# Gram products four samples wide in three PSUM banks, the sums of squares one step later, in a DLRM tower

## Chip, core and metric

The kernel runs on one NeuronCore of one Trainium2 chip, in float32 throughout. The metric is the device time of one execution in microseconds; for the kernel before it is the median of three runs. A traced execution stands beside it, and every duration below is from that one. The trace names the engines PE (TensorE matmul), PEld (TensorE weight load), DVE (VectorE), ACT (ScalarE), POOL (GpSimd) and SP (the queue that starts plain DMAs).

## The reference, cut to what matters

```python
e = stack([tbl_f[ids[:, f]] for f in range(26)], axis=1)      # 2048 x 26 x 64, gathered rows
x = layer_norm(dense @ Wd.T, gd, bd)                          # 2048 x 128
y = layer_norm(einsum('bnd,ed->bne', e, Ws), gs, bs)          # norm over 128
y = layer_norm(einsum('bne,pn->bep', y, Wsi), gsi, bsi)       # norm over the 32 mixes
T = concatenate([x[:, None, :], swapaxes(y, 1, 2)], axis=1)   # 2048 x 33 x 128
Z = einsum('bnd,bmd->bnm', T, T)                              # Gram matrix of each sample
z = layer_norm(Z[:, TRIL_I, TRIL_J] @ Wl.T, gl, bl)[:, :384]
h = relu(concatenate([z, dense], 1) @ W_top1 + b_top1)
h = relu(h @ W_top2 + b_top2)
return h @ W_top3
```

## The kernel before

The batch of 2048 samples is cut into 16 units of 128 samples, and a unit into 4 chunks of 32, so 64 chunks pass through a pipeline. The order of the work is written out by hand: each engine has its own loop over the same numbered steps (`for s in range(STEPS)`), and in step `s` it does each stage for the chunk that lies a fixed lag behind, by constants such as `TURN_AT = 1` and `PROD_AT = 3`. Nothing else ties the engines together than the semaphores that the stages wait for. Eight steps make up a super-unit of 256 samples, and the work that comes once in a unit or super-unit is spread over them.

**POOL** (line 314) does nothing but start the gathers: 26 in a unit, each with 128 table rows of 64 floats, into a ring of three unit buffers `emb`. A chunk has 8 gathers in the first quarter of a unit and 6 in the others. Four of them start once the chunk two before has been transposed (`turned`), the rest once the first round of products of the chunk four before is done (`z_done`).

**A chunk's way.** `turn` (L382) transposes the gathered rows through `bank_t`, and ACT copies them out (`rows_out`, L644). `gram` (L391) gives what DVE needs to find each row's variance (L932 to L942); with a square root on ACT (L649) DVE scales the rows in place (`scale_e`, L948 and L951). One step later `mix` (L405) multiplies by the mixing weights into `bank_u`, ACT copies that to `us` (`mixed_out`, L654), and `project` (L416) fills the two `bank_y`. DVE adds a bias into `tt` (`add_bias`, L963), ACT squares (`squares`, L662), and DVE sums the squares at the end of the same step (`sum_s`, L970). In the next step ACT takes the root (`root_s`, L667), DVE inverts it and scales `tt` (`scale_t`, L976 and L980), and TensorE forms the **products** (L430): the Gram blocks.

**The products.** `tt` holds the samples in groups of `WIDE = 2`, the two interleaved element by element. One matmul takes a group's 64 columns of y as the stationary side and 68 columns (x, a column of ones, and y, for both samples) as the moving side, and writes 64 partitions; the 32x34 blocks of a sample with itself are used, those of two different samples are not. Groups alternate between the lower and the upper 64 PSUM partitions. The 16 groups of a chunk are done in two rounds of eight, round 0 in `bank_z` and round 1 in `bank_t`, each ended by one `z_done`. Each float32 matmul stands as two MATMUL and two LDWEIGHTS records. ACT copies each round to `zbig` (`products_out`, L675, 272 elements per partition, the last index runs over four groups) and signals `zc_ok`. The next step's `turn` waits for that, since it writes `bank_t`; the next `scale_t` waits too, since its 32 scale factors stand at the end of `bank_z`.

**Behind the products**, once per unit, twelve DMAs on SP move `zbig` to `zs` (L356), ACT lays them out (L682), and `flat` (L442) multiplies by the weights of the Gram entries, followed by a norm, a transpose and, once per super-unit, the dense layers (`top1` L465, `top2` L526, `top3` L533). The dense input's own branch (L544 to L556) fills column 0 of `tt` and of `zbig`.

Within a step TensorE's order is turn, mix, gram, project, products, top1, flat, top2, dense branch, turn_z, top3. ACT's is rows_out, root_s, mixed_out, the rarer stages, root_e, products_out, squares. DVE's is scale_t, times_e and reduce_e, add_bias, scale_e, sum_s.

Of the kernel before, what the change touches and what calls it, by code (L numbers as in the profile page):

```python
# [44 lines left out]
NU = B // UNIT  # L45
# [6 lines left out]
ZC = PR + 2  # L52
# [9 lines left out]
GROUPS = ((0, 4), (4, 7), (7, 10), (10, 13))  # L62
PIECES = ((0, 2), (2, 4), (4, 6))
HALVES = ((0, 2), (2, 4)), ((4, 6), (6, 7)), ((7, 9), (9, 10)), ((10, 12), (12, 13))
WIDE = 2
TILE = PR * WIDE
ROUNDS = ((0, 4), (4, 8))
NR = len(ROUNDS)


# [12 lines left out]
    return out  # L83


TURN_AT, GRAM_AT, SCALE_AT, MIX_AT, PROJ_AT, CHAIN_AT, PROD_AT, ZOUT_AT = 1, 1, 1, 2, 2, 2, 3, 3
XCOL_AT, SUMCOL_AT, MOVE_AT, FLAT_AT, TURNZ_AT, GAINZ_AT = 2, 3, 6, 8, 11, 12
TOP1_AT, TOP2_AT, TOP3_AT = (17, 18, 19), 23, 24
LAST = NSUP - 1
TAIL = 8 * LAST + 7  # L90
LAST1_AT, LAST2_AT, LAST3_AT = (TAIL + 6, TAIL + 7), (TAIL + 7, TAIL + 8), (TAIL + 8, TAIL + 9)
RELU1_AT, RELU2_AT = (TAIL + 7, TAIL + 8), (TAIL + 8, TAIL + 9)
STEPS = TAIL + 11


def chunk(s, lag):

    c = s - lag
    return (c // 4, c % 4) if 0 <= c < 4 * NU else None
# [8 lines left out]
def sup(s, lag):  # L108

    c = s - lag  # L110
    return c // 8 if c >= 0 and c % 8 == 0 and c // 8 < NSUP else None


def x_of(s, part):
    if s == part:
        return 0
    i = sup(s, part - 4)
    return i if i else None


def top1_of(s, part):
    if s == TAIL + (3, 3, 4)[part]:
        return LAST - 1
    j = sup(s, TOP1_AT[part])
    return j if j is not None and j < LAST - 1 else None


def top2_of(s):
    if s == TAIL + 5:
        return LAST - 1  # L130
    j = sup(s, TOP2_AT)
    return j if j is not None and j < LAST - 1 else None


def top3_of(s):
    if s == TAIL + 6:
        return LAST - 1
    j = sup(s, TOP3_AT)
    return j if j is not None and j < LAST - 1 else None
# [8 lines left out]

def flat_of(s):
    if s > TAIL:  # L150
        return {TAIL + 1: (NU - 2, (0,)), TAIL + 2: (NU - 2, (1, 2)), TAIL + 5: (NU - 1, (0, 1, 2))}.get(s)
    for piece in range(3):
        u = unit(s, FLAT_AT + piece)
        if u is not None:
            return u, (piece,)
    return None


def turn_z_of(s):
    if s > TAIL:  # L160
        return {TAIL + 3: NU - 2, TAIL + 6: NU - 1}.get(s)
    return unit(s, TURNZ_AT)


def gains_z_of(s):
    if s > TAIL + 1:
        return {TAIL + 5: NU - 2, TAIL + 7: NU - 1}.get(s)
    return unit(s, GAINZ_AT)


# [4 lines left out]
def dlrm(nc, x_in, out):  # L175
    with ExitStack() as ctx:
# [58 lines left out]
        part = sb("part", [P, MAXD])  # L235
# [16 lines left out]
        bank_z = ps("bank_z")  # L252
# [31 lines left out]
        def after(eng, s, value):  # L284

            if value > 0:
                eng.wait_ge(s, value)
# [12 lines left out]
        @block.gpsimd  # L300
        def _(pool):
            pool.wait_ge(ids_ok, 1)
            for u in range(NU):
                e = u % EB
                for c in range(4):
                    after(pool, mixed, 4 * (u - EB) + min(c + 2, 4))
                    after(pool, turned, 4 * u + c - 1)
                    for part, (t0, t1) in enumerate(HALVES[c]):
                        if part == 1:
                            after(pool, z_done, NR * (4 * u + c - 4) + 1)  # L310
                        for t in range(t0, t1):
                            for a in range(2):
                                col = 2 * TILES * u + 2 * t + a
                                pool.indirect_dma_start(  # L314
                                    emb[:, e, t, D * a:D * a + D], None, x_in["tables"],
                                    bass.IndirectOffsetOnAxis(ap=ids[:, col:col + 1], axis=0),
                                ).then_inc(emb_in[e][c], 16)
# [50 lines left out]
        def _(pe):  # L368
# [7 lines left out]
            def turn(u, k):  # L376
                e, (t0, t1) = u % EB, GROUPS[k]
                pe.wait_ge(emb_in[e][k], 16 * 2 * (t1 - t0) * (u // EB + 1))
                after(pe, embt_ok, 4 * u + k)
                after(pe, zc_ok, NR * (4 * u + k - 2))  # L380
                for t in range(t0, t1):
                    mm = pe.transpose(bank_t[:, P * (t - t0):P * (t - t0) + P], emb[:, e, t, :], eye[:, :])  # L382
                mm.then_inc(turned, 1)
# [11 lines left out]
            def mix(u, h):  # L395
                e = u % EB
                pieces = mix_pieces(h)
                if u == 0 and h == 0:
                    pe.wait_ge(pre_v, 9)
                pe.wait_ge(scaled, 4 * u + h + 1)  # L400
                after(pe, u_ok, 4 * u + h)
                for c, (t, lo, cnt) in enumerate(pieces):
                    o = PR * (lo - GRP * h)
                    w0 = PR * (lo - first_sample(t))
                    mm = pe.matmul(  # L405
                        bank_u[:, o:o + PR * cnt], emb[:, e, t, :],
                        mix_w[:, t, :, :].rearrange("p s v -> p (s v)")[:, w0:w0 + PR * cnt],
                        start=(c == 0), stop=(c == len(pieces) - 1), skip_group_check=True)
                mm.then_inc(mixed, 1)
# [9 lines left out]
            def products(u, h, i):  # L419
                if i == 0:  # L420
                    pe.wait_ge(t_ok, 4 * u + h + 1)
                    pe.wait_ge(xcol_ok, u + 1)
                after(pe, zc_ok, NR * (4 * u + h))
                o_bank = (bank_z, bank_t)[i]
                g0, g1 = ROUNDS[i]
                for g in range(g0, g1):
                    for q in range(4 // WIDE):
                        o = ZC * WIDE * (g - g0)
                        some = tt[:, u % 2, 4 // WIDE * (8 * h + g) + q, :, :].rearrange("p c w -> p (c w)")
                        mm = pe.matmul(o_bank[TILE * q:TILE * q + TILE, o:o + ZC * WIDE],  # L430
                                       some[:, C0 * WIDE:ZC * WIDE], some, start=True, stop=True)
                mm.then_inc(z_done, 1)
# [141 lines left out]
            for s in range(STEPS):  # L574
# [11 lines left out]
                    project(*c)  # L586
                pd = chunk(s, PROD_AT)
                if pd:
                    products(*pd, 0)
                    products(*pd, 1)  # L590
                for piece in range(3):
                    j = top1_of(s, piece)
                    if j is not None:
# [5 lines left out]
                j = top2_of(s)  # L599
                if j is not None:  # L600
                    top2(j)
                if s == TAIL + 5:
                    open_last()
                i = x_of(s, 0)
                if i is not None:
# [25 lines left out]
        def _(act):  # L631
# [38 lines left out]
            def products_out(u, h, i):  # L670
                act.wait_ge(z_done, NR * (4 * u + h) + i + 1)
                if h == 0 and i == 0:
                    after(act, zs_in[u % 2], 12 * 16 * (u // 2))
                g0, g1 = ROUNDS[i]
                act.copy(zbig[:, u % 2, :, C0:CZ, 8 * h + g0:8 * h + g1],  # L675
                         (bank_z, bank_t)[i][:, 0:ZC * WIDE * (g1 - g0)].rearrange("p (g c w) -> p w c g", c=ZC, w=WIDE)
                         ).then_inc(zc_ok, 1)

            def z_rows(u):
# [112 lines left out]
            for s in range(STEPS):  # L792
                c = chunk(s, GRAM_AT)
                if c:
                    rows_out(*c)
                c = chunk(s - 1, CHAIN_AT)
                if c:
                    root_s(*c)
                c = chunk(s, PROJ_AT)
                if c:  # L800
                    mixed_out(*c)
                u = unit(s - 2, MOVE_AT)
                if u is not None:
                    z_rows(u)
# [18 lines left out]
                a = half_of(s, RELU2_AT)  # L823
                if a is not None:
                    last_relu2(a)
                if s == TAIL + 10:
                    last_store()
                i = x_of(s - 1, 1)
                if i is not None:
# [11 lines left out]
                if se:  # L841
                    root_e(*se)
                if pd:
                    products_out(*pd, 0)
                    products_out(*pd, 1)
                if pj:
                    squares(*pj, 0)
                    squares(*pj, 1)
# [12 lines left out]
        def _(dve):  # L861
# [153 lines left out]
                                  ALU.subtract, ALU.mult).then_inc(zn_ok, 1)  # L1015

            for s in range(STEPS):
                c = chunk(s - 1, CHAIN_AT)
                if c:
                    scale_t(*c)  # L1020
                late(s)
                u = turn_z_of(s)
                if u is not None:
                    stats_h(u)
                i = x_of(s, 1)
                if i is not None:
                    stats_x(i)
                pj, se = chunk(s, CHAIN_AT), chunk(s, SCALE_AT)
                if se:
                    times_e(*se)  # L1030
                    reduce_e(*se)
                if u is not None:
                    norm_h(u)
                if i is not None:
                    norm_x(i)
                if pj:
                    add_bias(*pj)
                if se:
                    scale_e(*se)
                if pj:  # L1040
                    sum_s(*pj)


def order():
# [99 lines left out]
```

## Time and profile before

| what | value |
|---|---|
| median of 3 runs | 749.22 us (747.25 to 753.62) |
| profiled execution, its own time | 745.51 us |
| its span | 743.7 us |
| PE busy | 581.6 us (78%), 4327 matmul records |
| DVE busy | 440.1 us (59%) |
| ACT busy | 333.8 us (45%) |
| POOL busy | 393.4 us (53%), 416 gathers |
| mean DMA rate | 40 GB/s |

The span is the traced part, and 1.8 us of the profiled execution lie around it. A busy PE is not a PE at its peak: starts of matmuls are recorded, their ends are modelled. In the views, "idle before" is the time in which an engine stood still ahead of an instruction, with what ended it: "issue" means that nothing in the trace explains it, and "remote" that a semaphore's change ended it which the trace pins on no instruction near by. A timeline row merges instructions of one kind that follow each other: start, length, engine, line, what it writes and reads, count, and in brackets the idle time ahead.

### The profile page before, as it was taken

Reading aid. Unit: us, or ns where it says so; the run is one execution under the profiler, and the core shown is the slowest. Engines: PE = TensorE matmul, PEld = TensorE weight load, DVE = VectorE, ACT = ScalarE, POOL = GpSimd, SP = SyncE. Lnnn points to the kernel's source line nnn. Section 1 sums busy time; section 2 is a strip of 40 time slices with the busy share of each in tenths; the row PEclk is TensorE's granted clock in tenths of the full one; section 3 lists DMA queues with packets and bytes.
Section 4 is the critical chain, followed back from the end, with each engine's and each line's share of the span. In section 5 each row is a group of like instructions: output and inputs, shape, how many; then the busy total and the mean of one; then the engine's idle time right before and its main releaser. Section 6 shows DMA issues by size and latency. Waiting matters only on the chain.

```text
span 743.7 us, 11685 instructions
## 1 busy us (share of the span) xinstructions
PE 581.6 (78%) x4327; PEld 406.3 (55%) x4327; DVE 440.1 (59%) x806; ACT 333.8 (45%) x731; POOL 393.4 (53%) x420
## 2 busy tenths in 40 slices
PE   1557786977888789887987789778878879878888
PEld 1335454645555556645565566545556556646567
DVE  4388666775577456474655745656555756567600
ACT  1244443555354454544444554444535544555413
POOL 6665665666566555556555655565656655562000
PEclk9979898899999889999899999999999989999999
DMA  7610111111111201112011111112111111111000
GB/s 247 241 24 21 42 23 42 23 35 30 20 41 24 54 19 33 28 27 52 17 41 20 35 44 21 40 22 56 22 32 29 31 33 22 39 24 31 4 19 1
DMA packets 28152, 29.89 MB, mean 40 GB/s; under 512 B 9784, under 2 KB 20544, under 8 KB 27712
## 3 DMA queue, kind: packets, MB, share of 16 engines
q0 software_dynamic: 13312, 13.66, 8.9%
q1 hardware_dynamic: 14456, 15.29, 6.5%
q8 instruction: 35, 0.57, 0.3%
q10 hardware_dynamic: 328, 0.20, 0.1%
q14 instruction: 21, 0.17, 0.1%
HBM read 23.01 MB, written 0.01 MB: 31 GB/s over the span
## 4 chain that ended last, share of the span: by engine, by line
PE 38%; issue 19%; ACT 17%; DVE 13%; another core or an unknown queue 11%; DMA 1%; SPq 1%; ACTq 0%
ACT sq L662 8%; PE bank_t L430 6%; PE bank_h L442 5%; PE bank_y L416 5%; PE bank_u L405 4%; PE bank_m L465 4%; PE bank_m L526 4%; PE bank_z L430 4%; DVE tt L980 3%; PE bank_g L391 3%; DVE ssum L970 2%; ACT zbig L675 2%; PE bank_t L382 1%; DVE bank_z L976 1%
## 5 line engine op out<-in xcount | busy, mean ns | idle before, releaser
L314 POOL DMA_INDIRECT emb<-in_tables,ids x416 | 393.2, 945 | 282.3 <-issue 105.5
L970 DVE TENSOR_REDUCE ssum<-sq 128x32 f32<-128x1024 f32 x64 | 78.1, 1220 | 143.0 <-ACT sq L662 125.5
L662 ACT ACTIVATE sq<-tt 128x512 f32<-128x512 f32 x128 | 129.5, 1118 | 3.5 <-DVE tt L963 2.4
L442 PE MATMUL bank_h<-wz,zr 128*128 128x512 f32 x192 | 99.4, 635 | 6.9 <-issue 4.3
L416 PE MATMUL bank_y<-us,proj 64*128 64x512 f32 x256 | 80.2, 707 | 27.7 <-issue 15.3
L405 PE MATMUL bank_u<-mix_w,emb 128*128 128x192 f32 (+4 forms) x512 | 90.3, 323 | 7.0 <-issue 4.5
L405 PEld LDWEIGHTS bank_u<-mix_w,emb 128*128 128x128 f32 x512 | 83.4, 206 | 10.8 <-issue 7.3
L391 PE MATMUL bank_g<-gram_w,embt 128*128 128x128 f32 x416 | 66.3, 302 | 25.9 <-ACT embt L644 19.1
L963 DVE TENSOR_TENSOR tt<-bank_y,biasc 128x512 f32<-128x512 f32 x128 | 82.0, 682 | 7.4 <-remote 6.6
L980 DVE TENSOR_TENSOR tt<-tt,bank_z 128x1024 f32<-128x1024 f32 x64 | 78.1, 1221 | 2.2
L391 PEld LDWEIGHTS bank_g<-gram_w,embt 128*128 128x128 f32 x416 | 56.5, 207 | 32.2 <-ACT embt L644 22.1
L430 PE MATMUL bank_t<-tt 128*64 128x68 f32 x1024 | 54.2, 234 | 23.3 <-issue 23.1
L430 PEld LDWEIGHTS bank_z<-tt 128*64 128x64 f32 x1024 | 38.2, 145 | 60.7 <-issue 31.3
L649 ACT ACTIVATE std<-var 128x8 f32<-128x8 f32 (+1 forms) x64 | 13.4, 209 | 121.6 <-DVE var L942 60.9
L932 DVE TENSOR_TENSOR prod<-bank_g,emb 128x512 f32<-128x512 f32 (+1 forms) x64 | 37.0, 578 | 41.6 <-remote 34.6
L675 ACT COPY zbig<-bank_z 128x272 f32<-128x272 f32 x64 | 24.5, 382 | 81.5 <-remote 53.8
L382 PE MATMUL bank_t<-eye,emb 128*128 128x128 f32 x208 | 36.8, 294 | 27.5 <-ACT zbig L675 14.7
L430 PEld LDWEIGHTS bank_t<-tt 128*64 128x64 f32 x1024 | 43.3, 146 | 27.2 <-issue 27.1
L644 ACT COPY embt<-bank_t 128x512 f32<-128x512 f32 (+1 forms) x64 | 33.0, 516 | 55.2 <-PE bank_t L382 26.5
L442 PEld LDWEIGHTS bank_h<-wz,zr 128*128 128x128 f32 x192 | 35.1, 197 | 39.6 <-issue 36.6
L976 DVE RECIPROCAL bank_z<-sstd 128x32 f32<-128x32 f32 x64 | 23.1, 361 | 53.0 <-ACT sstd L667 40.8
L382 PEld LDWEIGHTS bank_t<-eye,emb 128*128 128x128 f32 x208 | 26.3, 150 | 46.5 <-issue 42.5
(121 smaller groups left out, 679.9 us busy)
## 6 DMA issues: line engine op xcount, KB each, us to landing
emb<-in_tables,ids POOLq DMA_INDIRECT x416
zs<-zbig SPq DMA_DIRECT2D x62, 40.5 KB
zs<-zbig SPq DMA_DIRECT2D x62, 36.0 KB
dense<-in_dense SPq DMA_DIRECT2D x8, 256.0 KB
wfull<-in_wfull SPq DMA_DIRECT2D x1, 2048.0 KB
wz<-in_wrows SPq DMA_DIRECT2D x1, 1536.0 KB
w<-in_w SPq DMA_DIRECT2D x1, 1280.0 KB
zs<-zbig SPq DMA_DIRECT2D x62, 16.5 KB
```

The source lines that it names most:

```text
L314: pool.indirect_dma_start(emb[:, e, t, D * a:D * a + D], None, x_in["tables"], bass.IndirectOffsetOnAxis(ap=ids[:, col:col + 1], axis=0),) ...
L382: mm = pe.transpose(bank_t[:, P * (t - t0):P * (t - t0) + P], emb[:, e, t, :], eye[:, :])
L391: mm = pe.matmul(bank_g[:, o:o + P], embt[:, k % 2, o:o + P], gram_w[:, :], start=True, stop=True)
L405: mm = pe.matmul(bank_u[:, o:o + PR * cnt], emb[:, e, t, :], mix_w[:, t, :, :].rearrange("p s v -> p (s v)")[:, w0:w0 + PR * cnt], start=( ...
L416: mm = pe.matmul(bank_y[a][:, :], proj[q, :], us[q, h % 2, :], start=True, stop=True)
L430: mm = pe.matmul(o_bank[TILE * q:TILE * q + TILE, o:o + ZC * WIDE], some[:, C0 * WIDE:ZC * WIDE], some, start=True, stop=True)
L442: mm = pe.matmul(bank_h[:, :], zr[:, s, :], wz[:, s, :], start=(s == 0), stop=(s == SLOTS - 1))
L662: A(sq[:, GRP * a:GRP * a + GRP, :].rearrange("p (q w) v -> p q v w", w=WIDE), tt[:, u % 2, q0:q0 + n, C0:ZC, :], ACT.Square).then_inc(sq_ ...
L675: act.copy(zbig[:, u % 2, :, C0:CZ, 8 * h + g0:8 * h + g1], (bank_z, bank_t)[i][:, 0:ZC * WIDE * (g1 - g0)].rearrange("p (g c w) -> p w c ...
L963: TT(tt[:, u % 2, q0:q0 + n, C0:ZC, :], bank_y[a][:, :].rearrange("p (q w v) -> p q v w", w=WIDE, v=PR), biasc[:, :].unsqueeze(1).unsqueez ...
L970: dve.tensor_reduce(ssum[:, h % 2, :], sq[:, :, :], AX.X, ALU.add).then_inc(ssum_ok, 1)
L980: TT(y, y, srs.rearrange("p (q w) -> p q w", w=WIDE).unsqueeze(2).broadcast_to([P, n, PR, WIDE]), ALU.mult).then_inc(t_ok, 1)
```

## The change

`WIDE` becomes 4, so a group has four samples. A product matmul takes 128 columns as the stationary side and 136 as the moving side and fills all 128 partitions; a chunk has 8 of them in place of 16. A group takes 136 of a bank's 512 columns, so the chunk needs three rounds: three groups in `bank_z`, three in `bank_t`, two in `bank_u`. ACT copies 408, 408 and 272 elements per partition, with runs of three, three and two. `mix`, which writes `bank_u`, gets a wait for these copies, and the wait of `turn` covers all three rounds. `place_sum_x` becomes one copy in place of two.

The sums of squares move from the end of a step to the next one: DVE's order becomes scale_t, sum_s, times_e and reduce_e, add_bias, scale_e, with scale_t two steps behind add_bias. ACT copies `us` ahead of root_s. The products and every later stage come one step later, and the chunk numbers in POOL's wait and in those of `turn` go down by one, so they name products of the same step as before.

```diff
-WIDE = 2
+WIDE = 4
-ROUNDS = ((0, 4), (4, 8))
+ROUNDS = ((0, 3), (3, 6), (6, 8))
-TURN_AT, ..., PROJ_AT, CHAIN_AT, PROD_AT, ZOUT_AT = 1, 1, 1, 2, 2, 2, 3, 3
-XCOL_AT, SUMCOL_AT, MOVE_AT, FLAT_AT, TURNZ_AT, GAINZ_AT = 2, 3, 6, 8, 11, 12
-TOP1_AT, TOP2_AT, TOP3_AT = (17, 18, 19), 23, 24
+TURN_AT, ..., PROJ_AT, CHAIN_AT, PROD_AT, ZOUT_AT = 1, 1, 1, 2, 2, 2, 4, 4
+XCOL_AT, SUMCOL_AT, MOVE_AT, FLAT_AT, TURNZ_AT, GAINZ_AT = 3, 4, 7, 9, 12, 13
+TOP1_AT, TOP2_AT, TOP3_AT = (18, 19, 20), 24, 25
...
-STEPS = TAIL + 11
+STEPS = TAIL + 12
...
# POOL, between the gathers of a chunk
-after(pool, z_done, NR * (4 * u + c - 4) + 1)
+after(pool, z_done, NR * (4 * u + c - 5) + 1)
# turn
-after(pe, zc_ok, NR * (4 * u + k - 2))
+after(pe, zc_ok, NR * (4 * u + k - 3))
# mix
+after(pe, zc_ok, NR * (4 * u + h - 2))
# products, products_out
-(bank_z, bank_t)[i]
+(bank_z, bank_t, bank_u)[i]
# ACT's loop
-c = chunk(s - 1, CHAIN_AT)
-if c:
-    root_s(*c)
 c = chunk(s, PROJ_AT)
 if c:
     mixed_out(*c)
+c = chunk(s - 1, CHAIN_AT)
+if c:
+    root_s(*c)
# DVE's loop
+c = chunk(s - 2, CHAIN_AT)
+if c:
+    scale_t(*c)
 c = chunk(s - 1, CHAIN_AT)
 if c:
-    scale_t(*c)
+    sum_s(*c)
 late(s)
...
 if se:
     scale_e(*se)
-if pj:
-    sum_s(*pj)
```

The steps at the end of the kernel, which are placed by `TAIL`, all move by one.

## Rows read from the trace of the kernel before

**Rows 1.** The page: busy time, share and instructions of each engine.
```profile
PE 581.6 (78%) x4327; PEld 406.3 (55%) x4327; DVE 440.1 (59%) x806; ACT 333.8 (45%) x731; POOL 393.4 (53%) x420
```

**Rows 2.** Waits: engine, line, what it waited for: us, times, longest.
```profile
DVE ssum L970 <- ACT sq L662: 125.5, 53, 6.3
...
POOL emb L314 <- remote: 56.0, 32, 2.3
POOL emb L314 <- PE bank_t L382: 51.6, 23, 4.2
POOL emb L314 <- PE bank_t L430: 45.3, 24, 3.2
...
PEld bank_z L430 <- issue: 31.3, 32, 1.5
PEld bank_z L430 <- DVE tt L980: 29.4, 32, 2.8
...
PE bank_t L430 <- issue: 23.1, 36, 1.4
```

**Rows 3.** The gathers' line: duration min/median/max, first and last start.
```profile
L314 POOL DMA_INDIRECT emb<-in_tables,ids x416: 938/944/1200, 4.1 to 675.1; - x139
```

**Rows 4.** Timeline of one light step.
```profile
314.95 0.94 POOL L314 DMA_INDIRECT emb<-in_tables,ids  x1 [0.70 <-PE bank_t L382]
...
317.74 0.69 PE L430 MATMUL bank_z<-tt 128*64 128x68 f32 x16
...
318.26 0.64 PE L430 MATMUL bank_t<-tt 128*64 128x68 f32 x16
...
318.70 0.94 POOL L314 DMA_INDIRECT emb<-in_tables,ids  x1 [0.30 <-issue]
...
320.94 0.39 ACT L675 COPY zbig<-bank_z 128x272 f32<-128x272 f32 x1 [0.83 <-remote]
321.18 0.94 POOL L314 DMA_INDIRECT emb<-in_tables,ids  x1 [1.53 <-remote]
321.23 0.39 ACT L675 COPY zbig<-bank_t 128x272 f32<-128x272 f32 x1
...
321.76 0.52 PE L382 MATMUL bank_t<-eye,emb 128*128 128x128 f32 x3 [0.52 <-ACT zbig L675]
...
323.67 0.94 POOL L314 DMA_INDIRECT emb<-in_tables,ids  x1 [0.30 <-issue]
```

**Rows 5.** Timeline of a step whose products come early.
```profile
436.19 0.83 PE L391 MATMUL bank_g<-gram_w,embt 128*128 128x128 f32 x6
...
438.09 0.69 PE L430 MATMUL bank_z<-tt 128*64 128x68 f32 x16
...
439.77 0.94 POOL L314 DMA_INDIRECT emb<-in_tables,ids  x1 [0.30 <-issue]
...
441.75 0.39 ACT L675 COPY zbig<-bank_z 128x272 f32<-128x272 f32 x1 [2.16 <-remote]
441.99 0.94 POOL L314 DMA_INDIRECT emb<-in_tables,ids  x1 [1.27 <-remote]
```

**Rows 6.** Timeline behind the last gather.
```profile
695.47 0.69 PE L430 MATMUL bank_z<-tt 128*64 128x68 f32 x16
...
696.21 0.39 ACT L675 COPY zbig<-bank_z 128x272 f32<-128x272 f32 x1 [1.71 <-PE bank_z L430]
```

**Rows 7.** Timeline, ACT alone, of a step with its two copies far apart.
```profile
198.53 0.39 ACT L675 COPY zbig<-bank_z 128x272 f32<-128x272 f32 x1 [1.17 <-PE bank_t L430]
202.87 0.39 ACT L675 COPY zbig<-bank_t 128x272 f32<-128x272 f32 x1 [3.95 <-remote]
```

**Rows 8.** Groups by line: busy us, mean ns of one, idle before.
```profile
L662 ACT ACTIVATE sq<-tt 128x512 f32<-128x512 f32 x128 | 129.5, 1118 | 3.5 <-DVE tt L963 2.4 <-issue 1.0
...
L654 ACT COPY us<-bank_u 128x512 f32<-128x512 f32 x64 | 36.8, 575 | 16.6 <-remote 8.9 <-PE bank_u L405 6.2 <-issue 1.3
...
L675 ACT COPY zbig<-bank_t 128x272 f32<-128x272 f32 x64 | 25.0, 390 | 22.8 <-remote 22.0 <-PE bank_t L430 0.7
```

More of the change, by code:

```diff
@@ L83, in mix_pieces @@
     return out
-TURN_AT, GRAM_AT, SCALE_AT, MIX_AT, PROJ_AT, CHAIN_AT, PROD_AT, ZOUT_AT = 1, 1, 1, 2, 2, 2, 3, 3
-XCOL_AT, SUMCOL_AT, MOVE_AT, FLAT_AT, TURNZ_AT, GAINZ_AT = 2, 3, 6, 8, 11, 12
-TOP1_AT, TOP2_AT, TOP3_AT = (17, 18, 19), 23, 24
+TURN_AT, GRAM_AT, SCALE_AT, MIX_AT, PROJ_AT, CHAIN_AT, PROD_AT, ZOUT_AT = 1, 1, 1, 2, 2, 2, 4, 4
+XCOL_AT, SUMCOL_AT, MOVE_AT, FLAT_AT, TURNZ_AT, GAINZ_AT = 3, 4, 7, 9, 12, 13
+TOP1_AT, TOP2_AT, TOP3_AT = (18, 19, 20), 24, 25
 LAST = NSUP - 1
 TAIL = 8 * LAST + 7
-LAST1_AT, LAST2_AT, LAST3_AT = (TAIL + 6, TAIL + 7), (TAIL + 7, TAIL + 8), (TAIL + 8, TAIL + 9)
-RELU1_AT, RELU2_AT = (TAIL + 7, TAIL + 8), (TAIL + 8, TAIL + 9)
-STEPS = TAIL + 11
+LAST1_AT, LAST2_AT, LAST3_AT = (TAIL + 7, TAIL + 8), (TAIL + 8, TAIL + 9), (TAIL + 9, TAIL + 10)
+RELU1_AT, RELU2_AT = (TAIL + 8, TAIL + 9), (TAIL + 9, TAIL + 10)
+STEPS = TAIL + 12
 def chunk(s, lag):
@@ L116, in x_of @@
         return 0
-    i = sup(s, part - 4)
+    i = sup(s, part - 3)
     return i if i else None
 def top1_of(s, part):
-    if s == TAIL + (3, 3, 4)[part]:
+    if s == TAIL + (4, 4, 5)[part]:
         return LAST - 1
@@ L128, in top2_of @@
 def top2_of(s):
-    if s == TAIL + 5:
+    if s == TAIL + 6:
         return LAST - 1
@@ L135, in top3_of @@
 def top3_of(s):
-    if s == TAIL + 6:
+    if s == TAIL + 7:
         return LAST - 1
@@ L150, in flat_of @@
     if s > TAIL:
-        return {TAIL + 1: (NU - 2, (0,)), TAIL + 2: (NU - 2, (1, 2)), TAIL + 5: (NU - 1, (0, 1, 2))}.get(s)
+        return {TAIL + 2: (NU - 2, (0,)), TAIL + 3: (NU - 2, (1, 2)), TAIL + 6: (NU - 1, (0, 1, 2))}.get(s)
     for piece in range(3):
@@ L159, in turn_z_of @@
 def turn_z_of(s):
-    if s > TAIL:
-        return {TAIL + 3: NU - 2, TAIL + 6: NU - 1}.get(s)
+    if s > TAIL + 1:
+        return {TAIL + 4: NU - 2, TAIL + 7: NU - 1}.get(s)
     return unit(s, TURNZ_AT)
 def gains_z_of(s):
-    if s > TAIL + 1:
-        return {TAIL + 5: NU - 2, TAIL + 7: NU - 1}.get(s)
+    if s > TAIL + 2:
+        return {TAIL + 6: NU - 2, TAIL + 8: NU - 1}.get(s)
     return unit(s, GAINZ_AT)
@@ L423, in products @@
                 after(pe, zc_ok, NR * (4 * u + h))
-                o_bank = (bank_z, bank_t)[i]
+                o_bank = (bank_z, bank_t, bank_u)[i]
                 g0, g1 = ROUNDS[i]
@@ L588, in _ @@
                 if pd:
-                    products(*pd, 0)
-                    products(*pd, 1)
+                    for i in range(NR):
+                        products(*pd, i)
                 for piece in range(3):
@@ L601, in _ @@
                     top2(j)
-                if s == TAIL + 5:
+                if s == TAIL + 6:
                     open_last()
@@ L675, in products_out @@
                 act.copy(zbig[:, u % 2, :, C0:CZ, 8 * h + g0:8 * h + g1],
-                         (bank_z, bank_t)[i][:, 0:ZC * WIDE * (g1 - g0)].rearrange("p (g c w) -> p w c g", c=ZC, w=WIDE)
+                         (bank_z, bank_t, bank_u)[i][:, 0:ZC * WIDE * (g1 - g0)].rearrange("p (g c w) -> p w c g", c=ZC, w=WIDE)
                          ).then_inc(zc_ok, 1)
@@ L795, in _ @@
                     rows_out(*c)
+                c = chunk(s, PROJ_AT)
+                if c:
+                    mixed_out(*c)
                 c = chunk(s - 1, CHAIN_AT)
@@ L798, in _ @@
                     root_s(*c)
-                c = chunk(s, PROJ_AT)
-                if c:
-                    mixed_out(*c)
                 u = unit(s - 2, MOVE_AT)
@@ L825, in _ @@
                     last_relu2(a)
-                if s == TAIL + 10:
+                if s == TAIL + 11:
                     last_store()
@@ L843, in _ @@
                 if pd:
-                    products_out(*pd, 0)
-                    products_out(*pd, 1)
+                    for i in range(NR):
+                        products_out(*pd, i)
                 if pj:
```

## The prediction

> **What bounds the kernel now.** I read the page first: no engine is busy all the time, and TensorE's 78% is a modelled figure [rows 1]. The waits come next [rows 2]. The largest is DVE's sum of squares waiting for ACT's squares, 125.5 us: squares, sum, root, inverse and scaling run in series ahead of the products, in every step. But a wait is worth only what its stage's last arrival is worth, so I went to the gathers. They start at 4.1 us, and the last of the 416 starts at 675.1 [rows 3]. Within a burst they start 1.25 us apart (three spacings from 314.95 to 318.70, [rows 4]). So 415 spacings are 519 us of the 671, and POOL's waits make the other 152. Of these, the waits for products come to 56.0 + 45.3 = 101.3 us in 56 times, and those for the transposes to 51.6 us in 23 [rows 2]. POOL is never far behind or ahead: what sets the pace until 675 us is its loop of four gathers, a wait for the products, two or four gathers, a wait for the next transpose.
>
> A light step shows the loop closed [rows 4]. Four gathers start from 314.95 to 318.70. The products' last record ends at 318.90, yet ACT's copy starts only at 320.94 and the next gather at 321.18, both released by the products. The two gathers then run back to back into the next burst at 323.67: a period of 8.72 us with no other gap than that wait. The release does not follow the products' end. In a step whose products start at 438.09, they end near 439.25 and the release comes at 441.75, 1.98 us after the fourth gather's start at 439.77 [rows 5]; in the light step it was 2.24 us after it. Behind the last gather, ACT's copy starts 0.74 us after the round's first matmul [rows 6]. I read this as a **hold**: what TensorE finishes while a burst of gathers flies is told to the others when the burst has landed. Why that is so the trace does not say. The consequence is that taking DVE's chain away from the products buys little in a light step, because the products already end before the hold does.
>
> **The change part by part.**
>
> *The chain leaves the path.* Now sum_s and root_s for a chunk run in the step before its scale_t, so the products wait for project alone. DVE still does the same 64 reduces and scalings. TensorE's weight loads stand still 31.3 + 29.4 = 60.7 us ahead of the products, 0.95 a step [rows 2], and this goes. What is late next in a light step is the hold. Products that come early were released 1.98 us after the fourth gather, those of the light step 2.24, and POOL's idle time was 1.27 against 1.53 and, over the 56 waits, 1.81 on average. If all came down to 1.27 it would be 56 x 0.54 = 30 us; the other end is nothing. I take half, **-15 us**.
>
> *The products.* Sixteen narrow matmul records, the two column halves side by side, take 0.52 us from round to round, so a chunk takes 1.04 us (317.74 to 318.26, [rows 4]). A record of 128 stationary and 128 moving columns takes between 0.83/6 = 0.138 us and, without the last one's modelled end of some 0.27, 0.56/5 = 0.112 [rows 5]. For 136 columns and 16 records that is 1.9 to 2.35 us; I take 1.9, since the records follow each other without a gap, so 0.86 us a step and 55 us in all are added to TensorE. In light steps they lie under the hold: project's end leaves the products over two microseconds before the release. Against them stand the 60.7 us above and the stalls within the products, 23.1 us in 36 times [rows 2], which I put down to too many records in flight while nothing is told; half as many records should end most of them. TensorE's balance is 55 - 60.7 - 23.1 = -29 us. It counts only where the next transpose is late, which is where POOL waits for it (51.6 us in 23 times). I take two thirds, **-20 us**; the ends are -52 and, if the stalls stay and the early start is worth nothing, +55 x 23/64 = +20.
>
> *The copies.* An ACT copy of 272 elements takes 390 ns, one of 512 takes 575 [rows 8], 0.77 ns for an element more; copies in a row follow each other 0.28 us apart (320.94 to 321.23, [rows 4]). So 408, 408 and 272 elements take 0.39 + 0.39 + 0.39 = 1.17 us in place of 0.67, 0.5 us later for the transpose and for squares. In the light step the transpose ends at 322.28, a burst can start 0.7 us behind it, and POOL was busy until 323.67 anyway: a slack of 0.69. So I cost the copies at **0**; if the slack is gone, 0.5 x 64 = +32. That is the step's narrowest cover, and there is one sign against it: squares, which writes single elements 32 apart, takes 1118 ns where a straight copy of as many elements takes 575 [rows 8]. The Trainium skill ("SBUF — State Buffer", Specifications) has SBUF in lines of 16 bytes, with a penalty for each access that crosses to a new line; the old copies write aligned runs of four floats, the new second round writes runs of three that straddle a line. From the two rows, 384 lines more cost 543 ns, 1.4 ns a line; the second round touches 272 lines where 102 would do, so by that rule the copies would take 0.24 us more, the slack would be overdrawn by about 0.05 and the sum would rise by some 3 us; without it, by nothing.
>
> *Other edits.* DVE's and ACT's passes over `tt` keep their element counts and change the innermost run from two to four; no row shows the new shapes. I bound squares between the copy's 575 ns and as much above 1118 as that is below it, and take 1118. `us` copied ahead of root_s helps project, and `place_sum_x` saves a copy off the path. The move DMAs keep number and size, and on SP only later loads queue behind them. The new wait in `mix` is for copies that `turn`, just ahead in TensorE's queue, has waited for already, so nothing new queues behind it. POOL's wait names products of the same step.
>
> *One step more.* Behind the last gather the products of the last chunk come a step later, but there the engines run on data alone, and each has its chain in front of it either way: between -2 and one such step of 7 us; **+2 us**.
>
> *Splits.* In one step round 0 was told in time and round 1 not: the copies start 4.34 us apart, where 0.28 is normal [rows 7]. POOL, released early, runs its six gathers without a gap, and round 1 comes only when all six have landed: 6.25 us of spacings, 2.4 to the release, about 2 to the next burst, 10.7 in place of 8.5, so 2.2 us each. Five such steps are in the trace, all but two of them with early products, and now all products are early, with a third round to be left behind. I add six, **+13 us**; the ends are 0 and the second rival.
>
> The **sum** is -15 - 20 + 0 + 2 + 13 = -20 us. On the profiled execution's 745.5 us that gives 725.5; this execution lies 3.7 us under the median of 749.2, so on the median it is **729 us**.
>
> **The rivals.**
>
> *Wider products make TensorE the bound, and nothing is won.* For it: 581.6 us busy already, 55 us of matmul and up to 32 us of copies added. Against it: the light step's TensorE waits for the copies. If the relief ends at the stalls (-23) and a third of the copies and of the products lands on the path (+11 +18), with -15, +2 and +13 as above, it is +6: **755**, at best 742.
>
> *The split becomes the rule: slower.* It is one mechanism, the early release of round 0 while rounds 1 and 2 are held behind POOL's second burst. For it: the early products, and the fact that POOL waits for round 0 alone. Against it: most steps with early products did not split, the one of [rows 5] among them. With 30 more splits in place of six, it is -33 + 30 x 2.2 = +33: **782**. It decides from 15 more splits on, where 33 us are used up.
>
> *The hold follows TensorE's records, not the gathers.* Half the records would then mean half the hold. For it: products are the densest records. Against it: rows 5, where an early end brought no early release. It would take about 1 us from each of the 56 waits, and the relief would come whole: -56 - 29 + 2 = -83, **666**.
>
> **How the numbers follow.** The forecast gets 0.50 (its own range is 708 to 745), the bound TensorE 0.17, the splits 0.23, the short hold 0.10. The range of 700 to 768 takes in the forecast, the first rival and the milder half of the splits; left out are the short hold and splits by the dozen, about 0.2. Within 1% (about what a measurement of this kernel can tell from no change) means 742 to 757. Faster: 0.45 of the forecast and 0.10, so 0.55. Same: 0.05 and 0.12 of the first rival, and 0.02 of mild splits, so 0.19. Slower: 0.05 and 0.21, so 0.26.
>
> **What the profile after would show.** Right: DVE's wait for squares is gone or off the chain, the products start about 3.5 us after the transpose, the first copy still about 2 us after the fourth gather, and POOL's wait for the transposes is roughly halved. The stalls within the products are rare if I have their cause. Wrong: a first copy that follows the products' end at once (the hold was theirs), POOL's waits for the transposes grown (TensorE or the copies bound), or many steps whose copies start 4 us apart (splits). The copies' own durations settle the question of runs of three: 0.49 us for 408 elements, or 0.7.

## The result, and the profile after

The changed kernel is **slower**: 767.86 us median against 753.76 (ten runs each), ratio 1.0185, 95% interval 1.0139 to 1.023: clear of no change, and near 2%. The forecast was faster, 729 us on a base of 749.2; its range of 700 to 768 just takes the time in, on the other side of the base. The profiled execution takes 769.02 us, its span is 767.2. Two experiments' traces are of executions slower than their medians, e9's (748.3 us, a slow state) and e14's (740.1 us against 730.2), so their spans are not read.

The page of the changed kernel, busy time by engine, answers to [rows 1]:

```profile
PE 609.9 (80%) x3303; PEld 457.5 (60%) x3303; DVE 442.9 (58%) x806; ACT 376.1 (49%) x779; POOL 394.7 (51%) x420
```

TensorE has 28 us more to do in 1024 fewer records, ACT 42 us more. The waits of the changed kernel (us, times, longest) answer to [rows 2]:

```profile
POOL emb L314 <- PE bank_t L382: 99.9, 32, 7.3
...
PEld bank_z L431 <- issue: 56.3, 62, 1.5
...
POOL emb L314 <- remote: 43.3, 13, 3.7
POOL emb L314 <- PE bank_u L406: 31.3, 14, 2.4
...
DVE ssum L971 <- ACT sq L663: 10.4, 43, 0.3
...
POOL emb L314 <- PE bank_z L431: 9.8, 6, 5.8
```

DVE's wait for the squares is gone, 125.5 us to 10.4. POOL's waits for the products are nearly gone too, and its waits for the transposes have doubled. The third row that was to go, the weight loads standing still ahead of the products, has stayed: 56.3 us. The gathers' line, against [rows 3], ends 19.4 us later:

```profile
L314 POOL DMA_INDIRECT emb<-in_tables,ids x416: 938/944/1279, 4.3 to 694.5; - x139
```

One place shows the new pattern. This is POOL's timeline of the changed kernel (start, length, what it does, idle time ahead and what ended it) over two steps:

```profile
215.83 0.94 POOL L314 DMA_INDIRECT emb<-in_tables,ids  x1 [2.30 <-PE bank_t L382]
...
219.57 0.94 POOL L314 DMA_INDIRECT emb<-in_tables,ids  x1 [0.30 <-issue]
220.82 0.95 POOL L314 DMA_INDIRECT emb<-in_tables,ids  x1 [0.30 <-PE bank_u L431]
...
224.56 0.95 POOL L314 DMA_INDIRECT emb<-in_tables,ids  x1 [0.30 <-issue]
229.05 0.94 POOL L314 DMA_INDIRECT emb<-in_tables,ids  x1 [3.54 <-remote]
```

ACT's timeline of the same stretch:

```profile
218.86 0.50 ACT L676 COPY zbig<-bank_z 128x408 f32<-128x408 f32 x1 [0.41 <-PE bank_z L431]
219.55 0.63 ACT L676 COPY zbig<-bank_t 128x408 f32<-128x408 f32 x1 [0.19 <-issue]
220.81 0.40 ACT L676 COPY zbig<-bank_u 128x272 f32<-128x272 f32 x1 [0.62 <-PE bank_u L431]
...
228.31 0.48 ACT L645 COPY embt<-bank_t 128x384 f32<-128x384 f32 x1 [5.08 <-remote]
...
234.20 0.50 ACT L676 COPY zbig<-bank_z 128x408 f32<-128x408 f32 x1 [2.07 <-issue]
236.63 0.63 ACT L676 COPY zbig<-bank_t 128x408 f32<-128x408 f32 x1 [1.94 <-PE bank_u L431]
238.05 0.39 ACT L676 COPY zbig<-bank_u 128x272 f32<-128x272 f32 x1 [0.79 <-remote]
```

And TensorE's:

```profile
217.86 0.96 PE L431 MATMUL bank_z<-tt 128*128 128x136 f32 x6
...
223.69 0.49 PE L382 MATMUL bank_t<-eye,emb 128*128 128x128 f32 x3
```

Round 0 ends at 218.82 and ACT copies it at 218.86. In [rows 4] and [rows 5] the copy came about 2 us after the fourth gather; here it comes 0.71 us before that gather starts. POOL, released so early, starts its fifth to eighth gathers without a gap. The next transpose's matmuls end at 224.18, yet ACT may read it only at 228.31 and POOL goes on at 229.05: 3.75 us after the eighth gather's start, the transpose is told. In the step behind it the three copies lie 3.85 us apart from first to last. From transpose to transpose (ends at 215.05, 224.18 and 240.80) that step takes 16.6 us, the one before it 9.1.

The pattern over all 64 steps is worked out from the traces below. "Late" counts steps whose first copy starts over 1.2 us after its round's last matmul (16 of the 59 in the kernel before stood behind other work of ACT; by the semaphore's own changes in the trace 54 first rounds were told over 1.2 us late there), "apart" those whose last copy starts over 1.5 us after the first. POOL's gaps beyond its 1.25 us spacing are split by what it waits for there.

```
kernel                          us   late  apart  products  transposes
before                       753.8     59      6        85          66
changed                      767.9      1     56        13         157
e1 wide only                 794.3     14     52         9         181
e2 shift only                774.6     51      9        93          86
e3 changed, last round       730.8     30     28        96          39
e5 before, last round        736.7     60      3       105          38
e6 wide only, last round     731.5     38     16       100          35
e7 shift only, last round    766.3     57      2       113          60
e9 shift, half the matmuls   746.5     10     31        21         130
e13 changed, fewer products  740.6     16      8        43          99
e14 the same, last round     730.2     17     12        74          67
```

### The profile page after: what moved, and what is told of

Read it like the earlier page. It is cut to its first block, busy times and chain, and to the rows that moved or that the text cites. A ratio compares the mean times of both kernels' runs of the same rounds, so it can differ in the third digit from the quotient of the medians.

```text
span 767.2 us, 9685 instructions
## 1 busy us (share of the span) xinstructions
PE 609.9 (80%) x3303; PEld 457.5 (60%) x3303; DVE 442.9 (58%) x806; ACT 376.1 (49%) x779; POOL 394.7 (51%) x420
## 4 chain that ended last, share of the span: by engine, by line
PE 52%; ACT 19%; another core or an unknown queue 16%; issue 8%; DVE 3%; ACTq 1%; DMA 1%; SPq 1%; DVEq 0%
ACT sq L663 10%; PE bank_y L417 9%; PE bank_g L391 8%; PE bank_u L431 7%; PE bank_z L431 7%; PE bank_t L431 5%; PE bank_m L466 4%; PE bank_u L406 4%; ACT zbig L676 3%; PE bank_h L443 3%; ACT embt L645 2%; PE bank_m L527 1%; PE bank_t L382 1%; DMA prod<-in_wsi 1%
## 5 line engine op out<-in xcount | busy, mean ns | idle before, releaser
L391 PE MATMUL bank_g<-gram_w,embt 128*128 128x128 f32 x416 | 72.3, 320 | 73.3 <-ACT embt L645 71.4
L391 PEld LDWEIGHTS bank_g<-gram_w,embt 128*128 128x128 f32 x416 | 60.8, 221 | 81.6 <-ACT embt L645 79.7
L977 DVE RECIPROCAL bank_z<-sstd 128x32 f32<-128x32 f32 x64 | 23.1, 360 | 138.1 <-ACT zbig L676 72.6
L406 PE MATMUL bank_u<-mix_w,emb 128*128 128x192 f32 (+4 forms) x512 | 87.0, 316 | 9.9 <-issue 9.4
L443 PE MATMUL bank_h<-wz,zr 128*128 128x512 f32 x192 | 89.8, 592 | 2.1 <-ACT zt L728 2.1
L417 PE MATMUL bank_y<-us,proj 64*128 64x512 f32 x256 | 84.2, 739 | 6.9 <-issue 6.3
L431 PEld LDWEIGHTS bank_z<-tt 128*128 128x128 f32 x384 | 54.7, 209 | 57.2 <-issue 56.3
L971 DVE TENSOR_REDUCE ssum<-sq 128x32 f32<-128x1024 f32 x64 | 78.0, 1219 | 14.9 <-ACT sq L663 10.4
L676 ACT COPY zbig<-bank_t 128x408 f32<-128x408 f32 x64 | 40.1, 627 | 66.6 <-PE bank_u L431 34.7
L431 PE MATMUL bank_z<-tt 128*128 128x136 f32 x384 | 68.2, 319 | 0.0
L431 PE MATMUL bank_t<-tt 128*128 128x136 f32 x384 | 58.0, 289 | 0.0
L431 PEld LDWEIGHTS bank_t<-tt 128*128 128x128 f32 x384 | 52.9, 202 | 0.0
```

What stands on the lines that cost most here:

```text
L391: mm = pe.matmul(bank_g[:, o:o + P], embt[:, k % 2, o:o + P], gram_w[:, :], start=True, stop=True)
L406: mm = pe.matmul(bank_u[:, o:o + PR * cnt], emb[:, e, t, :], mix_w[:, t, :, :].rearrange("p s v -> p (s v)")[:, w0:w0 + PR * cnt], start=( ...
L417: mm = pe.matmul(bank_y[a][:, :], proj[q, :], us[q, h % 2, :], start=True, stop=True)
L443: mm = pe.matmul(bank_h[:, :], zr[:, s, :], wz[:, s, :], start=(s == 0), stop=(s == SLOTS - 1))
L676: act.copy(zbig[:, u % 2, :, C0:CZ, 8 * h + g0:8 * h + g1], (bank_z, bank_t, bank_u)[i][:, 0:ZC * WIDE * (g1 - g0)].rearrange("p (g c w) - ...
L971: dve.tensor_reduce(ssum[:, h % 2, :], sq[:, :, :], AX.X, ALU.add).then_inc(ssum_ok, 1)
```

## The experiments

Each ratio is to the kernel before in runs on the same chip, with its 95% interval. There were four chips, on which the kernel before took 749.5 to 754.4 us, so across them it is the ratios that are compared.

**One part alone (e1, e2).** e1 is the kernel before with the wide products in three rounds:

```diff
-WIDE = 2
-ROUNDS = ((0, 4), (4, 8))
+WIDE = 4
+ROUNDS = ((0, 3), (3, 6), (6, 8))
# mix
+after(pe, zc_ok, NR * (4 * u + h - 1))
# products, products_out
-(bank_z, bank_t)[i]
+(bank_z, bank_t, bank_u)[i]
...
```

> Theory S (early release): with the first round of products told before the gathers of a burst have landed, POOL runs the whole burst of six or eight without a gap, and what TensorE finishes meanwhile (rounds 1 and 2, the next transpose) is told only when the burst is down. Theory T (work): the 128 x 136 matmuls on TensorE and the third copy on ACT are themselves on the path. Here the products are wide and in three rounds, but the sum of squares stays in front of them, so they start as late as before. S: no early release, 745 to 765 us, POOL's waits for the products still near 90 us. T: at least as slow as the changed kernel, 768 us or more, since the chain's relief is missing as well.

794.32 us, 1.054 (1.0459 to 1.0621). The time is T's, and a miss for S as I put it: the products start as late as before, and yet the first round is told early and POOL's waits for products vanish (9 us). The early release comes with the wide products, not with the early start. That the work alone does not make the 794 us, e6 below shows. The changed kernel, which has the shift besides, takes 26 us less.

e2 is the changed kernel with `WIDE` and `ROUNDS` as before:

```diff
-WIDE = 4
-ROUNDS = ((0, 3), (3, 6), (6, 8))
+WIDE = 2
+ROUNDS = ((0, 4), (4, 8))
```

> The chain is shifted one step, but the products stay two samples wide in two rounds. S: the products come early, POOL's waits for the products fall under 30 us and its waits for the transposes rise over 100 us, and the kernel is slower than before, 757 to 775 us. T: only the relief is left, 725 to 740 us.

774.56 us, 1.0261 (1.0165 to 1.0356): slower, as S had it, but not by its way: POOL's gaps for the products are 93 us, not under 30. Early narrow products are still told late, as a timeline of this kernel shows:

```profile
328.96 0.69 PE L431 MATMUL bank_z<-tt 128*64 128x68 f32 x16
...
330.45 0.94 POOL L314 DMA_INDIRECT emb<-in_tables,ids  x1 [0.30 <-issue]
...
332.49 0.39 ACT L676 COPY zbig<-bank_z 128x272 f32<-128x272 f32 x1 [1.96 <-remote]
332.73 0.94 POOL L314 DMA_INDIRECT emb<-in_tables,ids  x1 [1.33 <-remote]
332.77 0.39 ACT L676 COPY zbig<-bank_t 128x272 f32<-128x272 f32 x1
```

The products end near 330.1 and the copies start together at 332.49, 2.04 us after the fourth gather, as in [rows 5]. The stalls within the products grew from 23.1 us in 36 times to 41.7 in 55. So the shift brings nothing by itself, and costs with narrow products.

**POOL's release (e3, e4).** e3 is the changed kernel, with POOL waiting for the last round in place of the first:

```diff
-after(pool, z_done, NR * (4 * u + c - 5) + 1)
+after(pool, z_done, NR * (4 * u + c - 4))
```

> The changed kernel, with POOL's second part of a chunk released by the last round of products in place of the first. S: POOL stands still until all three rounds are told, the copies follow each other within 1.3 us, the steps that began with a late transpose (16 us) shorten, 735 to 755 us. T: TensorE and ACT have as much to do as before the edit and POOL starts later: 768 us or more.

730.79 us, 0.9684 (0.9609 to 0.976): one line turns 1.9% slower into 3.2% faster. POOL's waits in this kernel:

```profile
POOL emb L314 <- remote: 75.1, 32, 3.6
POOL emb L314 <- PE bank_u L431: 48.1, 29, 2.7
POOL emb L314 <- PE bank_t L382: 28.7, 14, 7.3
```

It waits for round 2 (bank_u L431) as it used to wait for round 0, and the waits for transposes fall under those of before.

e4 is the kernel before without that wait:

```diff
-after(pool, z_done, NR * (4 * u + c - 4) + 1)
```

> The kernel before, without POOL's wait for the products; its gathers then wait for the transposes alone. S: every burst runs through, the waits for the transposes take the place of the 101 us of waits for the products, and it is slower than before, 757 to 780 us. T: POOL is relieved and nothing is added to TensorE or ACT: 749 us or faster, down to 700.

851.66 us, 1.131 (1.1219 to 1.1401). POOL's waits for transposes come to 269.6 us in 60 times. That POOL starts gathers earlier makes the kernel slower, by far more than I expected.

**The release in the other kernels (e5, e6, e7).** The same one line in the kernel before, in e1 and in e2 (there, with the shift's lags, from `c - 5) + 1` to `c - 4)`):

```diff
-after(pool, z_done, NR * (4 * u + c - 4) + 1)
+after(pool, z_done, NR * (4 * u + c - 3))
```

> The kernel before, with POOL's wait moved from the first to the last of its two rounds, and nothing else. Theory S2 (the changed kernel loses because its first round is told to POOL while the last rounds are not): in the kernel before the two rounds are told together in 59 of 64 steps, so only the five split steps gain, at most 15 us: 735 to 755 us. Theory G (the later release is good for any of these kernels by itself): as much as in the changed kernel, 37 us, so about 715 us.

736.73 us, 0.9837 (0.9755 to 0.9919): in S2's range and far from G's 715. The later release is worth 13 us here and 37 us in the changed kernel. So the release decides whether the change costs anything: with the early one it costs 14 us, with the late one it is 6 us ahead (1.6% by the ratios, whose intervals just touch).

> Wide products in three rounds without the shift of the sum of squares, with POOL released by the last round. S2: the 794 us of the same kernel with the first round's release fall by 30 us or more, to 745 to 765 us, and stay above the 731 us of the shifted one, because the chain is still in front of the products. T (the work of the wide products and of three copies is on the path): 785 us or more.

731.48 us, 0.974 (0.9657 to 0.9822). It is 63 us under e1 and level with the shifted kernel's 731, where S2 had it behind: no gain from the shift shows here.

> The shift alone with narrow products in two rounds, POOL released by the last round. S2: narrow rounds are told together anyway, so it stays near its 775 us (760 to 780 us), and the wide products are what makes 731 us possible. T: without the wide products TensorE has less to do, 731 us or less.

766.3 us, 1.0219 (1.0136 to 1.0302), as S2 had it: narrow rounds are told together, so the line changes little.

**What delays the telling (e9).** e2 with half the matmuls, so that a part of the result is left out:

```diff
-for q in range(4 // WIDE):
+for q in range(4 // WIDE if u == 0 or g % 2 == 0 else 0):
```

> The shift alone with narrow products (775 us), with every second group of the products left out from the second unit on, so that a round has half the matmuls and as many records as a wide kernel's. Part of the computation is missing. Theory R (a round is told late because many TensorE records stand ahead of its signal): the first round is told early, POOL's waits for the products fall under 45 us, and the stalls within the products (41.7 us) vanish. Theory L (it is told late because the gathers are landing, however many records there are): the waits stay above 65 us.

746.52 us, 0.991 (0.9841 to 0.9979). Late steps fall from 51 to 10 and POOL's gaps for products from 93 to 21 us. The stalls within the products, first in e2, then here:

```profile
PE bank_t L431 <- issue: 41.7, 55, 2.3
...
PE bank_t L431 <- issue: 2.2, 4, 1.1
```

While gathers fly, half the matmuls are enough to have the first round told early, so theory L falls in its plain form. The run halves the records and the time that they take together and does not part the two; and the second round is still left behind (31 steps apart, POOL's gaps for the transposes up from 86 to 130 us).

Theory R in its plain form falls too, by the trace of e10 below: the kernel before with all its records, whose last gather starts at 121.6 us. Its stalls within the products are

```profile
PE bank_t L430 <- issue: 4.9, 7, 1.1
```

all seven ahead of 122 us, for 23.1 us in 36 times with gathers. Behind that, the semaphore's change stands in the trace 0.02 to 0.03 us after the round's last record in all 112 rounds, while in the kernel before it was 2.41 us at the median of the 60 first rounds told while gathers flew. In these runs a round is told late only when gathers are in flight, and then the number of matmuls ahead matters.

**Without gathers (e10, e11).** The later units work on rows already there:

```diff
-for u in range(NU):          # POOL's loop
+for u in range(EB):
-pe.wait_ge(emb_in[e][k], 16 * 2 * (t1 - t0) * (u // EB + 1))
+pe.wait_ge(emb_in[e][k], 16 * 2 * (t1 - t0))
```

> The kernel before without the gathers of the units after the third: the later units work on the rows that are in the three buffers. Its time is that of TensorE, ACT, DVE and SP with no gathers in flight. All theories: well under 749 us, 560 to 660 us; it is to be compared with the next run.

616.96 us (616.79 to 622.04).

> The changed kernel, likewise without the gathers of the units after the third. S2 (the change's loss comes from what POOL does with an early release): with no gathers it is faster than the run before it by 10 us or more, as the relief of the chain and the stalls was forecast. T (the work of wide products and three copies outweighs the relief): as slow as that run or slower.

633.19 us (629.07 to 635.11): 16 us slower, the added last step included. S2 missed and T was right: where no gathers set the pace, the added work costs. The pages, first of the kernel before without gathers, then of the changed one:

```profile
PE 527.8 (86%) x4327; PEld 381.6 (62%) x4327; DVE 437.2 (71%) x806; ACT 331.9 (54%) x731; POOL 74.6 (12%) x82
```

```profile
PE 568.4 (91%) x3303; PEld 434.3 (69%) x3303; DVE 439.7 (70%) x806; ACT 371.1 (59%) x779; POOL 76.1 (12%) x82
```

TensorE is busiest here by far, and has 40.6 us more to do.

**Work against release (e13, e14).** The changed kernel, and e3, without three of eight groups:

```diff
-for q in range(4 // WIDE):
+for q in range(4 // WIDE if u == 0 or g not in (2, 5, 7) else 0):
```

> The changed kernel with three of a chunk's eight groups of products left out from the second unit on (part of the computation is missing): 10 records a step in place of 16, some 0.7 us of TensorE's time a step, 46 us in all, about what the change added. T (the added work makes the loss): 745 us or less. S2 (the early release makes it): POOL still runs its bursts through, 755 us or more.

740.61 us, 0.9862 (0.9775 to 0.9949): T's side by the time. But the run does not keep the early release as it was: the copies lie apart in 8 steps in place of 56 and POOL's gaps for the products are 43 us in place of 13. It takes both away and does not part them.

> The same three groups left out, with POOL released by the last round. If TensorE's time is on the path there, up to 46 us under the 731 us of the full kernel: 685 to 710 us. If POOL's loop of gathers and releases is what sets the pace, 715 us or more.

730.24 us, 0.9706 (0.964 to 0.9772): nothing under e3's 730.79. Its TensorE row and that of e3 stand against each other:

```profile
PE 579.3 (78%) x2943; PEld 425.0 (58%) x2943; DVE 440.2 (60%) x806; ACT 367.9 (50%) x779; POOL 395.8 (54%) x420
```

```profile
PE 599.6 (82%) x3303; PEld 451.1 (62%) x3303; DVE 441.1 (60%) x806; ACT 369.6 (50%) x779; POOL 395.0 (54%) x420
```

360 records are gone, 41 us by the 0.115 us at which they follow each other (0.69 for six). Busy time falls by 20 us only; the granted clock is lower too, 0.914 to 0.934 over e14's executions against 0.941 to 0.962 over e3's, so part of the relief seems to be given back there. The 20 us that are left do not show in the time either. Leaving the groups out gives 27 us back, releasing POOL late 37, both 38: they are not two losses to be added. With a late release taking the work away gains nothing, which fits POOL's loop setting the pace. What the added work costs by itself under the early release is not shown.

**A better kernel (e8, e12, e15).** A unit's 26 gathers start in other portions, in e3, e6 and e5:

```diff
+BURSTS = ((0, 4), (4, 7)), ((7, 11), (11, 13)), ((13, 17), (17, 20)), ((20, 24), (24, 26))
-for part, (t0, t1) in enumerate(HALVES[c]):
+for part, (g0, g1) in enumerate(BURSTS[c]):
...
```

> The 731 us kernel (changed, POOL released by the last round), with a unit's 26 gathers given out as 7, 6, 7, 6 a step in place of 8, 6, 6, 6, so that no run of eight gathers is followed by a late transpose. If the run of eight is what makes each unit's long step (13.4 to 14.4 us against 9), 715 to 727 us; if that step's length comes from the layers at the end that TensorE does in it, 728 to 735 us.

722.02 us, 0.9637 (0.9562 to 0.9711): the lowest median of the kernels that do all the work. POOL's gaps for the transposes fall from 39 us in e3 to 18.

> Wide products without the shift, POOL released by the last round, the gathers given out as 7, 6, 7, 6. If the shift is worth nothing once POOL is released late, as 731 against 731 us says, this is as fast as the shifted one with even gathers (722 us): 715 to 728 us. If the even gathers need the early products, 728 to 735 us.

723.87 us, 0.9617 (0.9525 to 0.9709): no gain from the shift can be told.

> The kernel before (narrow products, no shift) with POOL released by the last round and the gathers given out as 7, 6, 7, 6. If the wide products are worth the 5 us that they were worth with uneven gathers (731 against 737), 726 to 732 us; if the best kernel owes them nothing, 719 to 725 us.

731.94 us, 0.9703 (0.9637 to 0.977): by the medians the wide products are worth 8 to 10 us of the best kernel, by the ratios 5 to 6. The intervals overlap, so a gain is likely and not shown.

## Why the prediction was wrong, step by step

- **What bounds the kernel.** POOL's loop, as said. The single line of POOL's wait gains 1.6% in e5 and 37 us in e3, e8's portions gain 9 us more, in e14 360 records less gain nothing, and without gathers (e10) 617 us are left of 753.
- **The hold.** I tied it to the burst alone: the first copy about 2 us after the fourth gather. With narrow products that stayed true (e2). With wide ones the first round is told at once: 1 late step in place of 59. This step failed. Gathers in flight are needed for the hold, as I had it (e10), but they are not enough: half the matmuls are told early too (e9).
- **The chain, -15 us.** DVE's wait went as forecast. The gain did not come under a late release (730.8 with the shift and 731.5 without it), and with narrow products the shift costs (766.3 against 736.7). Only with wide products and the early release it came, 767.9 against e1's 794.3; the forecast had not told these cases apart.
- **The products, -20 us.** The +55 was right: the changed kernel's three rounds take 1.95 us (217.86 to 219.81, where the next layer's matmuls start) in place of 1.04, so 58 us. The -23.1 was right: the changed kernel has no stall within its products. The **-60.7 us was misread**. It is the idle time of the weight loads, and while they idle TensorE streams the four matmuls of project, as one step of the kernel before shows:

```profile
415.18 0.30 PEld L416 LDWEIGHTS bank_y<-us,proj 64*128 64x128 f32 x4 [0.79 <-ACT us L654]
415.18 1.13 PE L416 MATMUL bank_y<-us,proj 64*128 64x512 f32 x4 [0.60 <-ACT us L654]
...
416.36 0.55 PEld L430 LDWEIGHTS bank_z<-tt 128*64 128x64 f32 x16 [0.88 <-issue]
416.36 0.69 PE L430 MATMUL bank_z<-tt 128*64 128x68 f32 x16
```

  Its groups by line, with their idle time last:

```profile
L430 PE MATMUL bank_z<-tt 128*64 128x68 f32 x1024 | 47.7, 239 | 3.5 <-DVE tt L980 2.0
L430 PEld LDWEIGHTS bank_z<-tt 128*64 128x64 f32 x1024 | 38.2, 145 | 60.7 <-issue 31.3 <-DVE tt L980 29.4
```

  TensorE itself stood still 3.5 us there, and the weight loads of the changed kernel still idle 57.2:

```profile
L431 PE MATMUL bank_z<-tt 128*128 128x136 f32 x384 | 68.2, 319 | 0.0
...
L431 PEld LDWEIGHTS bank_z<-tt 128*128 128x128 f32 x384 | 54.7, 209 | 57.2 <-issue 56.3 <-DVE tt L981 0.9
```

  So TensorE's balance was 55 - 3.5 - 23.1 = +28 us, not -29, and 28 us is what its busy time grew by. Without gathers, where there are few stalls to save, it grows by 40.6 us, and the time by 16.
- **The copies, 0.** Their forms in the changed kernel, duration min/median/max:

```profile
L676 ACT COPY zbig<-bank_z x64: 482/502/528, 66.2 to 726.6; 128x408 f32<-128x408 f32 x64
L676 ACT COPY zbig<-bank_t x64: 612/627/663, 67.5 to 727.0; 128x408 f32<-128x408 f32 x64
L676 ACT COPY zbig<-bank_u x64: 387/395/432, 68.1 to 727.5; 128x272 f32<-128x272 f32 x64
```

  The same 408 elements take 125 ns more in the round whose runs of three straddle a line. The rule of the Trainium skill ("SBUF — State Buffer", Specifications) agrees in the sign; the estimate from it, 0.24 us, was twice the size. Bank and round differ as well, and whether these 125 ns reach the path was not tried by itself.
- **One step more, +2.** From the last gather's start to the end it took 68.6 us (743.7 - 675.1) and takes 72.7 (767.2 - 694.5): +4.1, within the bounds.
- **Splits, +13.** I counted on 11 steps with copies apart; there are 56. The mechanism is the second rival's: POOL released by round 0 and the rest held behind its second part. Its 2.2 us each was too dear: e3, which takes the early release away, ends 28 such steps and saves 37 us, at most 1.3 each as an estimate. And its worst form, a transpose held behind eight gathers, I had not named.
- **The sum.** The rivals were not alternatives. The third (records set when a round is told) came true in its first half, but the prompt telling that I priced at -56 is what set off the second. And terms that share one path were added, where e3 and e13 each take back more than the 14 us of the loss, and the two together (e14) no more than e3 alone.

## What to carry to other kernels

A stage that finishes sooner also releases whoever waits for it: before pricing an earlier signal as a gain, follow the engine that it frees and what its next burst will hold up, and name in the wait the event after which that burst does no harm. Read an engine's idle time from its own stream: a weight load that waits costs nothing while matmuls stream.

## What the runs showed of the hardware that was not expected

While gathers fly, a semaphore of TensorE can be seen by others long after the record's end: the first copy started at a median of 2.43 us behind its round's last matmul in the kernel before, and 0.04 in the changed one. The Trainium skill ("Perfetto Trace Analysis", Tensor Engine Instruction) says that this end is an estimate and that the update goes out only when PSUM has acknowledged every byte. The traces agree that the update follows the end, and show that the estimate is not what is off: with no gather in flight the change stands 0.02 to 0.03 us behind it (e10). What delays it the page does not say. The runs show two things that matter, the gathers in flight (e10, and [rows 6]) and the matmuls ahead (e9). How they act together stays open, since in e3 the wide rounds were late in 30 steps although their records are as few as in the changed kernel. Starting gathers sooner cost 13% in e4, which no term of mine had room for; there every round that ended while gathers flew was told over 1.2 us late.
